# A second feed-forward's turned tokens in two buffers, and three normalized tiles in buffers of their own behind the relus

## The chip, the cores and the metric

The kernel runs on all 8 cores of one Trainium2 chip, two dies of four cores. Every core does the same work on one of 8 sequences of 4096 tokens, and the cores don't talk to each other. The time is in device microseconds (us) of the slowest core.

## The reference

Each sequence is 4096 x 1024 in float32. A feed-forward half step, an attention step and the same feed-forward half step again are added to it:

```python
x = x + 0.5 * ffn(layernorm(x)); x = x + attn(layernorm(x)); x = x + 0.5 * ffn(layernorm(x))

def ffn(x):                  # x_prev: the row before, zeros ahead of the first
    xr = mu_r * x + (1 - mu_r) * x_prev
    xk = mu_k * x + (1 - mu_k) * x_prev
    return sigmoid(xr @ W_r.T) * (square(relu(xk @ W_k.T)) @ W_v.T)

def attn(x):                 # causal, one head of 1024
    return softmax(mask((x @ W_q.T) @ (x @ W_k.T).T / 32)) @ (x @ W_v.T) @ W_o.T
```

(The reference scales by the square root of the last dimension, and its attention is over the whole width.)

## The kernel before

Tokens go in 32 tiles of 128 rows (`NT`) and 8 blocks of 512 (`NB`, four tiles each). All matmuls are bf16 and gather in the 8 banks of PSUM. The program of each engine is written out by hand and synchronised by semaphores. There are three stages.

The first feed-forward takes blocks n = 0 to 7. Each block has three kinds of products. Eight are of kind k (`mm_k`, L616, `xk` with `wk`); ScalarE evicts each with a relu (L1099) and squares it in place (L1101) into the tile `relu`. Four are of kind r (`mm_r`, L622, `xr` with `wr`), evicted by ScalarE with a sigmoid (`act_gate`, L1108). Four are of kind v (`mm_v`, L629, `relu` with `wv`), multiplied by the gate on VectorE (`dve_gate`, L922) and added to the tokens on GpSimd (`pool_add`, L508). `RV` is their order: r0 r1 v0 v1 r2 r3 v2 v3.

The attention stage runs `ORDER`, a list that each engine walks. S i is the scores of token tile i, O i its output, Q b the queries of block b. It goes from tile 31 down to tile 0. The products k, r and v of the second feed-forward's first block, n = 8, fill its end. The last entries are: S3, O6, S2, O5, S1, O4, S0, O3, k0, O2, k1, k2, O1, k3, k4, O0, k5, k6, k7, r0, r1, v0, v1, r2, r3, v2, v3. After O i, VectorE adds the output to the tokens in `x1` (L1015) and takes mean and variance (`dve_stats`, L838 to L842), GpSimd computes the scale (`pool_rstd`, L492 and L494, the tile `nb`), ScalarE normalizes into `xn3` (`act_norm3`, L1179, by way of L1077), and GpSimd stores the result in the HBM tensor `S_n3` (`pool_n3`, L585) and the tokens in `S_x2` (`pool_x2`, L576). `xn3` has two buffers, used in turn. So the normalization of tile i waits on `n3_st` until the store of tile i + 2 has landed:

```python
    def act_norm3(e, i):
        o = NT - 1 - i
        if o >= 2:
            e.wait_ge(n3_st[o % 2], 16 * (o // 2))
```

The second feed-forward takes blocks n = 8 to 15, which are token blocks 7 down to 0 (`BLK`). Its tokens come back by `sp_xnf` (L435), one DMA on SP's queue for each block: it reads 528 rows of `S_n3` and turns them on the way into the tile `xnf2`. VectorE takes the difference to the row before (`dve_diff`, L857) and mixes `xk` and `xr` from it (`dve_mix`, L866). `xnf2` is one buffer, so the load of block n waits until the `xr` of block n - 1 is mixed (L429). The first load, block 8, stands at S15 in SP's list; that of block 9 stands at the end of the list, behind the last load of `x1` (`sp_x1`, L423, tile 0). Behind it come the four loads of `x2`, the residual tokens of block 8 (`sp_x2`, L446). For later blocks the load of block n + 1 goes ahead of the four `x2` loads of block n.

SP's queue also carries the attention weights' turned copies (`sp_probs`, L411, from `pc` to `pT`). GpSimd's own DMA queue carries all stores. TensorE starts the products v of a block when all eight squares are done (`pe_v`, `sq_done`).

Of the kernel before, what the change touches and what calls it, by code (L numbers as in the profile page):

```python
# [17 lines left out]
PAD = 16  # L18
# [135 lines left out]
def build_program():  # L154
# [31 lines left out]
    def const(name, n, dt):  # L186
# [56 lines left out]
        "wv": at("wv2", 8192, BF16, aV + 16384),  # L243
        "r": [at(f"r2_{k}", 1024, F32, aK + 8192 + 4096 * k) for k in range(2)],
        "xk": at("xk2", 4096, BF16, aK + 24576),
        "xnf": at("xnf2", 8 * W, BF16, aK + 32768),
        "xr": [at("xr2_0", 4096, BF16, aK + 32768 + 8448), at("xr2_1", 4096, BF16, aK + 16384)],
        "relu": at("relu2", 4096, BF16, aK + 57344),
    }
    x2 = [at(f"x2_{k}", 1024, F32, aR + 4096 * k) for k in range(4)]  # L250

# [3 lines left out]
    def n2_buf(t):  # L255
        return xn2_last[t - NT + 4] if t >= NT - 4 else xn2[t % 2]

    def r_buf(n, m):
# [20 lines left out]
    kT_ld = [sem(f"kT_ld{k}") for k in range(2)]  # L279
    xnf_ld = sem("xnf_ld")  # L280
    bn_done = [sem(f"bn_done{k}") for k in range(3)]
    ag_done = [sem(f"ag_done{k}") for k in range(3)]
# [11 lines left out]
    x2_st = [sem(f"x2_st{k}") for k in range(4)]  # L294
    n3_st = [sem(f"n3_st{k}") for k in range(2)]
    x2_ld = [sem(f"x2_ld{k}") for k in range(4)]
    out_st = [sem(f"out_st{k}") for k in range(4)]
# [127 lines left out]
    def sp_xnf(e, n):  # L425

        b = BLK[n]
        if n > NB:
            e.wait_ge(xr_done, 8 * n)  # L429
        for t in range(4 * b - 1, 4 * b + 4):  # L430
            if t >= 0:
                e.wait_ge(n3_st[(NT - 1 - t) % 2], 16 * ((NT - 1 - t) // 2 + 1))
            else:
                e.wait_ge(zero_st, 16)
        e.dma_start_transpose(out=c3(F2["xnf"], W), in_=S_n3[S * b:S * b + W, :]).then_inc(xnf_ld, 16)  # L435

# [11 lines left out]
    def sp_attention(e):  # L448
        for what, i in ORDER:
            if what == "S":  # L450
                if i == 15:
                    wait_full(e, ("S", 16, 4))
                    sp_xnf(e, NB)
                sp_probs(e, i)
                if i >= NT - 4:
                    sp_x1(e, i)
            elif what == "O" and 3 <= i < NT - 1:
                sp_x1(e, i - 3)
        sp_xnf(e, NB + 1)
        for m in range(4):  # L460
            sp_x2(e, NB, m)

    def sp_ffn2(e):
        for n in range(NB + 1, 2 * NB):
            if n + 1 < 2 * NB:
                sp_xnf(e, n + 1)
            for m in range(4):
                sp_x2(e, n, m)
        last = 4 * BLK[2 * NB - 1]
        e.wait_ge(last_add, 1)  # L470
        e.dma_start(out=rows(out_hbm, last + 2), in_=x2[2][:]).then_inc(last_st, 16)
        for h in range(2):
            e.wait_ge(last_add, 2 + h)
            e.dma_start(out=rows(out_hbm, last + 3)[:, 512 * h:512 * h + 512],
                        in_=x2[3][:, 512 * h:512 * h + 512]).then_inc(last_st, 16)
        for m in range(4):
            e.wait_ge(out_st[m], 16 * (NB if m < 2 else NB - 1))
        e.wait_ge(last_st, 48)
# [103 lines left out]
    def pool_n3(e, i):  # L582
        o = NT - 1 - i
        e.wait_ge(nrm_done[2], o + 1)
        e.dma_start(out=S_n3[PAD + 128 * i:PAD + 128 * i + 128, :], in_=xn3[o % 2][:]).then_inc(n3_st[o % 2], 16)  # L585

    def pool_attention(e):
        for what, i in ORDER:
            if what == "O":
                pool_x2(e, i)  # L590
                if i < NT - 1:
                    pool_n3(e, i + 1)
                pool_rstd(e, 2, NT - 1 - i)
                if i == 0:
                    pool_n3(e, 0)
            elif what == "v":
                pool_add(e, NB, i)
# [255 lines left out]
    def dve_diff(e, n, lo, hi):  # L853

        F = ff(n)
        xf = c3(F["xnf"], W)
        e.tensor_sub(c3(F["xr"][n % 2])[:, lo:hi, :], xf[:, lo:hi, PAD:W],  # L857
                     xf[:, lo:hi, PAD - 1:W - 1]).then_inc(d_done, 1)

    def dve_mix(e, n, which, lo, hi):  # L860

        F = ff(n)
        xf = c3(F["xnf"], W)
        dst, o, done = (F["xk"], 8, xk_done) if which == "xk" else (F["xr"][n % 2], 0, xr_done)
# [31 lines left out]
    def dve_diff_all(e, n):  # L896
        if n == 1:
            for t in range(4, 8):
                wait_emptied(e, ("T", t))
        else:  # L900
            e.wait_ge(xnf_ld, 64 * (n - 1) if n < NB else 64 * (NB - 2) + 16 * (n - NB + 1))
        if n < NB and n >= 2 or n >= NB + 2:
# [272 lines left out]
    def act_norm3(e, i):  # L1175
        o = NT - 1 - i
        if o >= 2:
            e.wait_ge(n3_st[o % 2], 16 * (o // 2))
        act_norm(e, 2, o, x1[o % 4], xn3[o % 2])  # L1179

    def act_attention(e):
# [9 lines left out]
        for what, i in ORDER:  # L1191
# [6 lines left out]
            elif what == "O":  # L1198
                while late:
                    act_norm3(e, late.pop(0))  # L1200
                late.append(i)
            elif what == "k":
                act_relu(e, NB, i)
                while late:
                    act_norm3(e, late.pop(0))
            elif what == "r":
                act_gate(e, NB, i)
# [78 lines left out]
```

## Time and profile before

| | before |
|---|---|
| median of 3 runs | 1475.05 us (1474.59 to 1475.51) |
| the profiled execution | 1474.22 us |
| its span, slowest core (core 2) | 1472.7 us |
| spans of the 8 cores | 1465.2 to 1472.7 us |
| TensorE busy | 1419.1 us, 96% of the span |
| ScalarE, VectorE, GpSimd busy | 36%, 47%, 25% |
| chain that ended last | TensorE 89%, DMA 5%, VectorE 3%, GpSimd 2% |

The profile shows one execution. The span runs from the first to the last instruction of a core; the execution's time is 1.5 us longer than the slowest span. Busy time is the time in which an engine's instructions run; what it doesn't show is where the rest lies. The chain that ended last is followed back from the last instruction, at each step to what released it.

### The profile page before, as it was taken

What the parts mean: (1) busy time and instruction counts of PE and PEld (TensorE: products, weight loads), DVE (VectorE), ACT (ScalarE), POOL (GpSimd) and SP (SyncE); (2) the same over time, 40 slices, a digit from 0 to 9 for tenths busy, and PEclk for the clock granted to TensorE, in tenths of its full rate; (3) what the DMA queues carried; (4) which work ended last, traced back from release to release, by engine and by line L of the source; (5) the groups of instructions that cost most, each with busy time, mean ns of one, the idle gap of its engine ahead of it and who ended that gap; (6) DMA issues with size and microseconds to landing.
All of it is one profiled execution on the core that took longest, in us unless ns stands there. A gap on an engine that the chain in (4) does not pass through costs nothing.

```text
span 1472.7 us, 20478 instructions; the slowest of 8 cores (1465.2 to 1472.7 us)
## 1 busy us (share of the span) xinstructions
PE 1419.1 (96%) x6656; PEld 648.9 (44%) x6656; DVE 687.3 (47%) x1287; ACT 524.1 (36%) x852; POOL 370.5 (25%) x450
## 2 busy tenths in 40 slices
PE   5898999999999999999999999999999699999998
PEld 2333444444444444444444444444444244444443
DVE  6568888872300013433524434354456365444442
ACT  2454555454222324232322233332334333333322
POOL 4055554444400000001101101012223233333331
PEclk9899999999999999999999999999999899999999
DMA  8966665636750001443444525555589553454422
GB/s 143 203 138 144 155 164 142 159 87 133 159 95 0 1 0 26 96 125 84 90 94 94 127 66 126 107 127 131 118 171 239 122 149 125 130 144 144 144 98 75
DMA packets 205512, 172.12 MB, mean 117 GB/s; under 512 B 170448, under 2 KB 170448, under 8 KB 205408
## 3 DMA queue, kind: packets, MB, share of 16 engines
q1 hardware_dynamic: 179632, 92.05, 28.1%
q0 software_dynamic: 25312, 78.66, 20.4%
q8 instruction: 56, 0.92, 0.3%
q14 instruction: 48, 0.39, 0.1%
q10 hardware_dynamic: 464, 0.11, 0.0%
HBM read 92.38 MB, written 58.75 MB: 103 GB/s over the span
## 4 chain that ended last, share of the span: by engine, by line
PE 89%; DMA 5%; DVE 3%; POOL 2%; issue 1%; ACT 1%; SPq 0%; DVEq 0%; POOLq 0%; ACTq 0%
PE ps L778 15%; PE ps L797 15%; PE ps L629 15%; PE ps L622 13%; PE ps L616 12%; PE ps L766 8%; PE ps L754 8%; PE ps L741 4%; DMA wr<-wr 2%; DMA S_n<-xn 2%; DMA xs<-x 1%; DVE bn L838 1%; POOL xs L508 0%; DVE xk L866 0%; ACT xn L1077 0%
## 5 line engine op out<-in xcount | busy, mean ns | idle before, releaser
L629 PE MATMUL ps<-wv,relu 128*128 128x512 bf16 x1008 | 227.5, 385 | 18.4 <-issue 13.6
L622 PE MATMUL ps<-wr,xr 128*128 128x512 bf16 x1024 | 233.1, 386 | 10.0 <-DMA wr<-wr 5.5
L778 PE MATMUL ps<-K,Q 128*128 128x512 bf16 (+3 forms) x1152 | 233.1, 361 | 0.9 <-ACT Q L1195 0.9
L797 PE MATMUL ps<-V,pT 128*128 128x512 bf16 x1056 | 233.1, 379 | 0.0
L616 PE MATMUL ps<-xk,wk 128*128 128x512 bf16 x1024 | 226.8, 382 | 4.8 <-DVE xk L866 2.8
L1170 ACT ACTIVATE pc<-ps,nmax 128x512 bf16<-128x512 f32 (+1 forms) x144 | 93.6, 651 | 273.5 <-DVE nmax L989 187.8
L778 PEld LDWEIGHTS ps<-K,Q 128*128 128x128 bf16 x1152 | 110.5, 98 | 123.3 <-issue 1.4
L629 PEld LDWEIGHTS ps<-wv,relu 128*128 128x128 bf16 x1008 | 99.7, 99 | 141.6 <-issue 26.1
L622 PEld LDWEIGHTS ps<-wr,xr 128*128 128x128 bf16 x1024 | 100.8, 99 | 136.1 <-issue 20.0
L616 PEld LDWEIGHTS ps<-xk,wk 128*128 128x128 bf16 x1024 | 100.6, 98 | 127.9 <-issue 9.2
L922 DVE SCALAR_TENSOR_TENSOR r<-ps,r 128x1024 f32<-128x1024 f32 x63 | 76.5, 1221 | 172.2 <-PE ps L629 171.9
L797 PEld LDWEIGHTS ps<-V,pT 128*128 128x128 bf16 x1056 | 102.5, 98 | 120.7
L1108 ACT ACTIVATE r<-ps 128x1024 f32<-128x1024 f32 x64 | 65.0, 1020 | 208.5 <-PE ps L622 189.6
L576 POOL DMA_DIRECT2D S_x<-x x32 | 19.6, 612 | 451.8 <-DVE x L1015 451.3
L1015 DVE SCALAR_TENSOR_TENSOR x<-ps,linv,x 128x1024 f32<-128x1024 f32 x32 | 41.0, 1283 | 196.5 <-PE ps L797 196.0
L986 DVE TENSOR_REDUCE cmax<-ps 128x1 f32<-128x512 f32 (+1 forms) x144 | 93.0, 646 | 83.9 <-PE ps L778 76.7
L508 POOL TENSOR_TENSOR x<-x,r 128x1024 f32<-128x1024 f32 x30 | 82.7, 2756 | 188.4 <-DVE r L922 188.2
L492 POOL TENSOR_TENSOR rstd<-ve,half 128x1 f32<-128x1 f32 x96 | 68.4, 712 | 235.8 <-DVE ve L842 235.1
L1099 ACT ACTIVATE relu<-ps 128x512 bf16<-128x512 f32 x128 | 75.8, 592 | 129.9 <-PE ps L616 129.6
L866 DVE SCALAR_TENSOR_TENSOR xk<-xr,mu_sb,xnf 128x512 bf16<-128x512 bf16 x128 | 88.6, 760 | 61.9 <-PE ps L616 60.0
L866 DVE SCALAR_TENSOR_TENSOR xr<-xr,mu_sb,xnf 128x512 bf16<-128x512 bf16 x128 | 112.6, 942 | 1.6
L766 PE MATMUL ps<-K,A 128*128 128x512 bf16 x512 | 111.8, 379 | 0.2 <-ACT pc L1170 0.2
(62 smaller groups left out, 1128.7 us busy)
## 6 DMA issues: line engine op xcount, KB each, us to landing
x<-S_x SPq DMA_DIRECT2D x64, 512.0 KB, 3.9
xs<-x SPq DMA_DIRECT2D x32, 512.0 KB, 5.3
S_x<-xs POOLq DMA_DIRECT2D x32, 512.0 KB, 3.6
S_x<-x POOLq DMA_DIRECT2D x32, 512.0 KB, 4.4
out<-x POOLq DMA_DIRECT2D x30, 512.0 KB, 4.0
S_n<-xn POOLq DMA_DIRECT2D x32, 256.0 KB, 5.8
wk<-wk POOLq DMA_DIRECT2D x16, 256.0 KB, 5.8
wr<-wr POOLq DMA_DIRECT2D x16, 256.0 KB, 10.1
```

The source lines that it names most:

```text
L508: e.tensor_tensor(x[:], x[:], r_buf(n, m)[:], ALU.add).then_inc(add_done, 1)
L616: return e.matmul(bank(b), c3(F["wk"], 1024)[:, c, 128 * oc:128 * oc + 128], c3(F["xk"])[:, c, :], start=(c == 0), stop=(c == 7))
L622: t = e.matmul(bank(b + h), c3(F["xr"][n % 2])[:, c, 128 * m:128 * m + 128], c3(F["wr"], 1024)[:, c, 512 * h:512 * h + 512], start=(c == 0 ...
L629: t = e.matmul(bank(b + h), c3(F["relu"])[:, c, 128 * m:128 * m + 128], c3(F["wv"], 1024)[:, c, 512 * h:512 * h + 512], start=(c == 0), st ...
L754: i = e.matmul(bank(b + h), K[:, t // 4, c, 128 * (t % 4):128 * (t % 4) + 128], m3[:, c, 512 * h:512 * h + 512], start=(c == 0), stop=(c = ...
L766: t = e.matmul(bank(p), a3[:, c, 128 * oc:128 * oc + 128], K[:, b, c, :], start=(c == 0), stop=(c == 7))
L778: t = e.matmul(bank(p)[:, 0:w], q3[:, k, 128 * (i % 4):128 * (i % 4) + 128], K[:, c, k, 0:w], start=(k == 0), stop=(k == 7 and c < len(wid ...
L797: t = e.matmul(bank(p + h), c3(pT[g % RING], 128)[:, j, :], V[:, 4 * c + j, 512 * h:512 * h + 512], start=(a == 0 and j == 0), stop=(a == ...
L866: e.scalar_tensor_tensor(c3(dst)[:, c, :], c3(F["xr"][n % 2])[:, c, :], mu[:, o + c:o + c + 1], xf[:, c, PAD - 1:W - 1], ALU.mult, ALU.add ...
L922: e.scalar_tensor_tensor(r[:], v, 0.5, r[:], ALU.mult, ALU.mult).then_inc(h, 1)
L986: e.reduce_max(cmax[s][:, c:c + 1], bank(b)[:, 0:w], AX.X).then_inc(cm_done, 1)
L1170: e.activation(pc[g % RING][:, 0:w], bank(b)[:, 0:w], AF.Exp, bias=nmax[s][:, c:c + 1], scale=0.03125, accum_out=csum[s][:, c:c + 1]).then ...
```

## The change

It has four parts. First, `xnf2` becomes two buffers with a semaphore each, so that the load of block n waits for the `xr` of block n - 2; the tiles `r2`, `xr2_1` and `relu2` move to other places in SBUF to make room. Second, the load of block 9 stands at S11 of SP's list, and for later blocks the load of block n + 1 stands between the second and the third `x2` load of block n. Third, the normalized tiles 2, 1 and 0 have buffers of their own (`xn3_last`), so that their normalizations wait for no store; those of tiles 1 and 0 stand behind the eighth square, ahead of the first gate, and GpSimd stores them after its last scale. Fourth, SP's load of `x1` for tile 1 stands behind the turned weights of tile 0.

```diff
-        "r": [at(f"r2_{k}", 1024, F32, aK + 8192 + 4096 * k) for k in range(2)],
+        "r": [at(f"r2_{k}", 1024, F32, aR2 + 4096 * k) for k in range(2)],
         "xk": at("xk2", 4096, BF16, aK + 24576),
-        "xnf": at("xnf2", 8 * W, BF16, aK + 32768),
-        "xr": [at("xr2_0", 4096, BF16, aK + 32768 + 8448), at("xr2_1", 4096, BF16, aK + 16384)],
-        "relu": at("relu2", 4096, BF16, aK + 57344),
+        "xnf": [at(f"xnf2_{k}", 8 * W, BF16, aK + 32768 + 8448 * k) for k in range(2)],
+        "xr": [at("xr2_0", 4096, BF16, aK + 32768 + 16896), at("xr2_1", 4096, BF16, aK + 8192)],
+        "relu": at("relu2", 4096, BF16, aK + 16384),
     }
+    xn3_last = [at(f"xn3_{k + 2}", 1024, BF16, aK + 57856 + 2048 * k) for k in range(3)]
...
+    def n3_buf(o):
+        return xn3_last[o - NT + 3] if o >= NT - 3 else xn3[o % 2]
...
 def sp_xnf(e, n):
         b = BLK[n]
-        if n > NB:
-            e.wait_ge(xr_done, 8 * n)
+        if n > NB + 1:
+            e.wait_ge(xr_done, 8 * (n - 1))
         for t in range(4 * b - 1, 4 * b + 4):
-            if t >= 0:
+            if 0 <= t < 3:
+                e.wait_ge(n3_last_st, 48)
+            elif t >= 0:
...
-        e.dma_start_transpose(out=c3(F2["xnf"], W), in_=S_n3[S * b:S * b + W, :]).then_inc(xnf_ld, 16)
+        e.dma_start_transpose(out=c3(xnf_buf(n), W), in_=S_n3[S * b:S * b + W, :]).then_inc(xnf2_ld[n % 2], 16)
...
 def sp_attention(e):
                     sp_xnf(e, NB)
+                if i == 11:
+                    sp_xnf(e, NB + 1)
                 sp_probs(e, i)
                 if i >= NT - 4:
                     sp_x1(e, i)
-            elif what == "O" and 3 <= i < NT - 1:
+                if i == 0:
+                    sp_x1(e, 1)
+            elif what == "O" and 3 <= i < NT - 1 and i != 4:
                 sp_x1(e, i - 3)
-        sp_xnf(e, NB + 1)
         for m in range(4):
             sp_x2(e, NB, m)
 
     def sp_ffn2(e):
         for n in range(NB + 1, 2 * NB):
+            sp_x2(e, n, 0)
+            sp_x2(e, n, 1)
             if n + 1 < 2 * NB:
                 sp_xnf(e, n + 1)
-            for m in range(4):
-                sp_x2(e, n, m)
+            sp_x2(e, n, 2)
+            sp_x2(e, n, 3)
...
 def pool_attention(e):
                 pool_x2(e, i)
-                if i < NT - 1:
-                    pool_n3(e, i + 1)
-                pool_rstd(e, 2, NT - 1 - i)
                 if i == 0:
+                    pool_rstd(e, 2, NT - 1)
+                    pool_n3(e, 1)
                     pool_n3(e, 0)
+                else:
+                    if i < NT - 1:
+                        pool_n3(e, i + 1)
+                    pool_rstd(e, 2, NT - 1 - i)
...
 def act_norm3(e, i):
         o = NT - 1 - i
-        if o >= 2:
+        if 2 <= o < NT - 3:
             e.wait_ge(n3_st[o % 2], 16 * (o // 2))
-        act_norm(e, 2, o, x1[o % 4], xn3[o % 2])
+        act_norm(e, 2, o, x1[o % 4], n3_buf(o))
...
 def act_attention(e):
             elif what == "O":
-                while late:
+                while late and late[0] > 1:
                     act_norm3(e, late.pop(0))
                 late.append(i)
             elif what == "k":
                 act_relu(e, NB, i)
+                while late and late[0] > 1:
+                    act_norm3(e, late.pop(0))
+            elif what == "r":
                 while late:
                     act_norm3(e, late.pop(0))
-            elif what == "r":
                 act_gate(e, NB, i)
```

The instructions and their tiles on ScalarE, VectorE, GpSimd and SP stay the same in number; TensorE's list is the same in both. Three places show the moves. In the names, the last number is that of the tile; `xn3_0` is the buffer of even counts, `x1_2` the tokens of tile 1, `x1_3` those of tile 0.

ScalarE at the end of the attention stage, from the fifth relu of block 8 to its first gate. Before, each normalization stands among the relus:

```order
L1077 ACTIVATE xn3_0_164<-x1_2_162,nb2_62,rstd2_59 128x1024
L1099 ACTIVATE relu2_175<-ps0 128x512
L1101 ACTIVATE relu2_175<-relu2_175 128x512
L1099 ACTIVATE relu2_175<-ps0 128x512
L1101 ACTIVATE relu2_175<-relu2_175 128x512
L1077 ACTIVATE xn3_1_165<-x1_3_163,nb2_62,rstd2_59 128x1024
L1099 ACTIVATE relu2_175<-ps1 128x512
L1101 ACTIVATE relu2_175<-relu2_175 128x512
L1099 ACTIVATE relu2_175<-ps1 128x512
L1101 ACTIVATE relu2_175<-relu2_175 128x512
L1108 ACTIVATE r2_0_169<-ps2 128x1024
```

The same stretch now:

```order
L1121 ACTIVATE relu2_176<-ps0 128x512
L1123 ACTIVATE relu2_176<-relu2_176 128x512
L1121 ACTIVATE relu2_176<-ps0 128x512
L1123 ACTIVATE relu2_176<-relu2_176 128x512
L1121 ACTIVATE relu2_176<-ps1 128x512
L1123 ACTIVATE relu2_176<-relu2_176 128x512
L1121 ACTIVATE relu2_176<-ps1 128x512
L1123 ACTIVATE relu2_176<-relu2_176 128x512
L1099 ACTIVATE xn3_3_178<-x1_2_162,nb2_62,rstd2_59 128x1024
L1099 ACTIVATE xn3_4_179<-x1_3_163,nb2_62,rstd2_59 128x1024
L1130 ACTIVATE r2_0_169<-ps2 128x1024
```

The normalizations of tiles 1 and 0 have moved behind the eighth square, into buffers of their own.

SP's queue at S11, between the loads of `x1` for tiles 12 and 11. Before:

```order
L423 DMA x1_3_163<-S_x1 128x1024
L411 DMA_TRANSPOSE pT10_154<-pc10_138 128x4x128
L411 DMA_TRANSPOSE pT8_152<-pc8_136 128x4x128
L411 DMA_TRANSPOSE pT9_153<-pc9_137 128x4x128
L423 DMA x1_0_160<-S_x1 128x1024
```

Now:

```order
L432 DMA x1_3_163<-S_x1 128x1024
L446 DMA_TRANSPOSE xnf2_1_173<-S_n3 128x8x528
L420 DMA_TRANSPOSE pT10_154<-pc10_138 128x4x128
L420 DMA_TRANSPOSE pT8_152<-pc8_136 128x4x128
L420 DMA_TRANSPOSE pT9_153<-pc9_137 128x4x128
L432 DMA x1_0_160<-S_x1 128x1024
```

The load of block 9 has come ahead of the turned weights of tile 11.

SP's queue at the end of the attention stage, from the turned weights of tile 1 to the first loads for block 9. Before:

```order
L411 DMA_TRANSPOSE pT14_158<-pc14_142 128x2x128
L423 DMA x1_2_162<-S_x1 128x1024
L411 DMA_TRANSPOSE pT15_159<-pc15_143 128x1x128
L423 DMA x1_3_163<-S_x1 128x1024
L435 DMA_TRANSPOSE xnf2_172<-S_n3 128x8x528
L446 DMA x2_0_176<-S_x2 128x1024
L446 DMA x2_1_177<-S_x2 128x1024
L446 DMA x2_2_178<-S_x2 128x1024
L446 DMA x2_3_179<-S_x2 128x1024
L435 DMA_TRANSPOSE xnf2_172<-S_n3 128x8x528
L446 DMA x2_0_176<-S_x2 128x1024
L446 DMA x2_1_177<-S_x2 128x1024
```

Now:

```order
L420 DMA_TRANSPOSE pT14_158<-pc14_142 128x2x128
L420 DMA_TRANSPOSE pT15_159<-pc15_143 128x1x128
L432 DMA x1_2_162<-S_x1 128x1024
L432 DMA x1_3_163<-S_x1 128x1024
L457 DMA x2_0_180<-S_x2 128x1024
L457 DMA x2_1_181<-S_x2 128x1024
L457 DMA x2_2_182<-S_x2 128x1024
L457 DMA x2_3_183<-S_x2 128x1024
L457 DMA x2_0_180<-S_x2 128x1024
L457 DMA x2_1_181<-S_x2 128x1024
L446 DMA_TRANSPOSE xnf2_0_172<-S_n3 128x8x528
```

The load of block 9 is gone from the head of the `x2` loads, that of `x1` for tile 1 stands one place later, and the load of block 10 stands behind two `x2` loads.

## Rows read from the trace of the kernel before

**Rows 1.** Spans and granted clock of the cores.

```profile
core 1: 1465.2 us, clock 0.991
core 2: 1472.7 us, clock 0.987
...
core 5: 1467.9 us, clock 0.991
...
core 7: 1467.6 us, clock 0.989
```

**Rows 2.** Timeline, TensorE, core 2: start us, us, instructions, [idle before, releaser].

```profile
1130.57 3.61 PE L616 MATMUL ps<-xk,wk 128*128 128x512 bf16 x16 [2.08 <-ACT relu L1099]
1134.02 7.07 PE L622 MATMUL ps<-wr,xr 128*128 128x512 bf16 x32
1154.71 9.62 PE L629 MATMUL ps<-wv,relu 128*128 128x512 bf16 x32 [13.62 <-issue]
...
1177.98 13.98 PE L616 MATMUL ps<-xk,wk 128*128 128x512 bf16 x64
```

**Rows 3.** Chain that ended last, core 2: start us, us, what.

```profile
1117.79 6.81 DMA S_n<-xn
...
1126.54 19.58 DMA S_n<-xn
```

**Rows 4.** Timeline, ScalarE, core 2.

```profile
1128.70 1.24 ACT L1077 ACTIVATE xn<-x,nb,rstd 128x1024 bf16<-128x1024 f32 x1 [1.52 <-DMA S_n<-xn]
...
1146.26 1.24 ACT L1077 ACTIVATE xn<-x,nb,rstd 128x1024 bf16<-128x1024 f32 x1 [13.92 <-DMA S_n<-xn]
...
1152.87 0.63 ACT L1101 ACTIVATE relu<-relu 128x512 bf16<-128x512 bf16 x1
1153.52 1.28 ACT L1108 ACT_TABLE_LOAD   x1
```

**Rows 5.** Timeline, SP's queue, core 2, end of the attention stage.

```profile
1123.63 14.51 SPq L435 DMA_TRANSPOSE xnf<-S_n  x1
1138.29 3.61 SPq L446 DMA_DIRECT2D x<-S_x  x4
```

**Rows 6.** Windows, core 2: stretch, us, busy us of each engine, granted clock, DMA share, GB/s.

```profile
1154.00:1165.00 11.00, 10.29 (x36) 4.21 (x37) 1.78 (x2) 2.74 (x3) 2.34 (x1) 0.73 0.19 77
1164.00:1171.00 7.00, 7.00 (x34) 3.19 (x33) 6.37 (x4) 1.02 (x1) 5.64 (x4) 1.00 0.18 75
```

**Rows 7.** Timeline, TensorE, cores 1, 5, 7 in turn: first products v of block 8.

```profile
1147.14 9.73 PE L629 MATMUL ps<-wv,relu 128*128 128x512 bf16 x32 [6.35 <-issue]
...
1150.34 9.18 PE L629 MATMUL ps<-wv,relu 128*128 128x512 bf16 x32 [9.65 <-issue]
...
1149.29 9.72 PE L629 MATMUL ps<-wv,relu 128*128 128x512 bf16 x32 [7.95 <-issue]
```

**Rows 8.** Timeline, GpSimd, core 2: scale of tile 2, a store of block 9.

```profile
1127.85 0.26 POOL L494 TENSOR_SCALAR nb<-mv,rstd 128x1 f32<-128x1 f32 x1 [0.17 <-POOL rstd L492]
...
1212.18 0.57 POOL L513 DMA_DIRECT2D out<-x  x1 [0.76 <-POOL x L508]
```

**Rows 9.** Timeline, ScalarE, core 7: normalization of tile 2.

```profile
1128.94 1.24 ACT L1077 ACTIVATE xn<-x,nb,rstd 128x1024 bf16<-128x1024 f32 x1 [1.02 <-POOL nb L494]
```

**Rows 10.** Timeline, SP's queue, core 2, around S11.

```profile
999.24 0.32 SPq L423 DMA_DIRECT2D x<-S_x  x1
1011.73 3.87 SPq L411 DMA_TRANSPOSE pT<-pc  x3
```

**Rows 11.** All loads of L435, core 2: time from issue to landing.

```profile
DMA to landing us min/median/max: 8.9/10.3/26.6
```

**Rows 12.** Timeline, VectorE, core 2.

```profile
1168.06 7.22 DVE L866 SCALAR_TENSOR_TENSOR xk<-xr,mu_sb,xnf 128x512 bf16<-128x512 bf16 x8 [0.18 <-DVE xr L857]
...
1203.58 4.16 DVE L866 SCALAR_TENSOR_TENSOR xr<-xr,mu_sb,xnf 128x512 bf16<-128x512 bf16 x3
...
1233.52 5.40 DVE L866 SCALAR_TENSOR_TENSOR xk<-xr,mu_sb,xnf 128x512 bf16<-128x512 bf16 x8 [10.39 <-PE ps L616]
```

More of the change, by code:

```diff
@@ L256, in n2_buf, with xnf_buf @@
         return xn2_last[t - NT + 4] if t >= NT - 4 else xn2[t % 2]
+    def n3_buf(o):
+        return xn3_last[o - NT + 3] if o >= NT - 3 else xn3[o % 2]
+    def xnf_buf(n):
+        return F1["xnf"] if n < NB else F2["xnf"][n % 2]
     def r_buf(n, m):
@@ L280, in build_program @@
     xnf_ld = sem("xnf_ld")
+    xnf2_ld = [sem(f"xnf2_ld{k}") for k in range(2)]
     bn_done = [sem(f"bn_done{k}") for k in range(3)]
@@ L295, in build_program @@
     n3_st = [sem(f"n3_st{k}") for k in range(2)]
+    n3_last_st = sem("n3_last_st")
     x2_ld = [sem(f"x2_ld{k}") for k in range(4)]
@@ L584, in pool_n3 @@
         e.wait_ge(nrm_done[2], o + 1)
-        e.dma_start(out=S_n3[PAD + 128 * i:PAD + 128 * i + 128, :], in_=xn3[o % 2][:]).then_inc(n3_st[o % 2], 16)
+        h = n3_last_st if i < 3 else n3_st[o % 2]
+        e.dma_start(out=S_n3[PAD + 128 * i:PAD + 128 * i + 128, :], in_=n3_buf(o)[:]).then_inc(h, 16)
     def pool_attention(e):
@@ L855, in dve_diff @@
         F = ff(n)
-        xf = c3(F["xnf"], W)
+        xf = c3(xnf_buf(n), W)
         e.tensor_sub(c3(F["xr"][n % 2])[:, lo:hi, :], xf[:, lo:hi, PAD:W],
@@ L862, in dve_mix @@
         F = ff(n)
-        xf = c3(F["xnf"], W)
+        xf = c3(xnf_buf(n), W)
         dst, o, done = (F["xk"], 8, xk_done) if which == "xk" else (F["xr"][n % 2], 0, xr_done)
@@ L899, in dve_diff_all @@
                 wait_emptied(e, ("T", t))
+        elif n < NB:
+            e.wait_ge(xnf_ld, 64 * (n - 1))
         else:
-            e.wait_ge(xnf_ld, 64 * (n - 1) if n < NB else 64 * (NB - 2) + 16 * (n - NB + 1))
+            e.wait_ge(xnf2_ld[n % 2], 16 * ((n - NB) // 2 + 1))
         if n < NB and n >= 2 or n >= NB + 2:
```

## The prediction

> **What bounds the kernel now.** I read the page first: TensorE is busy in 96% of the span, and its slices are full except at the start, at the very end and in the one from 1141 to 1178 us. So only time that TensorE stands still, or runs slowly, can be won. Then I read the spans of the cores, since the slowest one is the result: core 2 ends at 1472.7 us, cores 1, 5 and 7 at 1465.2, 1467.9 and 1467.6 [rows 1]. Then the timeline of TensorE on core 2 over the weak slice [rows 2]. It shows three losses in a row. The products k6 and k7 of block 8 start 2.08 us late, behind a relu. The products r0 and r1 run from 1134.02 to 1141.1 us, and then the engine is idle for 13.62 us, until v0 starts at 1154.71. And v0 with v1 takes 9.62 us where the 32 matmuls ahead of them took 7.07. The granted clock was 0.73 in the stretch that holds v0 and v1, and 1.00 in the next [rows 6]; TensorE had just been idle for 13.62 us. So the second loss, 2.55 us, hangs on the first.
>
> What held v0? It needs eight squares, and the eighth began at 1152.87 us and took 0.63 [rows 4]; v0 followed. ScalarE was late because the normalization of tile 1, which stands between the fourth and the fifth relu, began at 1146.26 after a wait of 13.92 us for a store of `S_n3` [rows 4]. The chain of waits names that store: tile 3's, issued at 1126.54, took 19.58 us to land, while that of tile 5, issued at 1117.79, took 6.81 [rows 3]. Between the two, at 1123.63, SP issued the turning load of block 9, and the issue alone took 14.51 us [rows 5]. So the reader is to see one chain: turning load, late store, blocked buffer of `xn3`, ScalarE, squares, v0.
>
> **The change part by part.** Own buffers and a later place for tiles 1 and 0: no normalization then stands between the third relu and the eighth square, and those left ahead of it (tiles 3 and 2) wait at most for tile 5's store, which is issued 5.8 us before the turning load was. On core 2, k7 ends at 1134.2 (1130.57 and 3.61, [rows 2]). A relu and a square behind it cost some 1.3 us (twice the 0.63 of [rows 4], an estimate), so the eighth square is done near 1136, 5 us before r1 ends. The 13.62 us go whole, and with them the 2.55 us of slow matmuls.
>
> Tile 2's own buffer: its normalization started at 1128.70 after 1.52 us of waiting for a store [rows 4]. Its scale was ready at 1128.1 (1127.85 and 0.26, [rows 8]), so it starts about 0.5 us earlier, and relu 2, k6 and k7 with it. On core 7 the same normalization waited for the scale, not the store [rows 9]: nothing to win there. The rest of the 2.08 us stays, as tile 3 still waits for tile 5's store.
>
> Two normalizations between the eighth square and the first gate: 2 x 1.24 us and the table load's 1.28 [rows 4] put the first sigmoid near 1139.8, while r0 and r1 have their banks until r2 and r3 need them, 7 us behind r1's end. This costs nothing; the cover is v0 and v1. GpSimd stores the two tiles behind them; only block 15's load reads them, so nobody waits.
>
> The load of block 9 at S11: SP issued the `x1` load of tile 12 at 999.24 and the turned weights of tile 11 at 1011.73 [rows 10], so it was idle for some 12 us between. Loads of this kind land in 8.9 us at best, 10.3 in the middle and 26.6 at worst [rows 11]. The middle one lies inside the hole. The worst would put the weights of tile 11 some 15 us late, and they are used only behind the outputs of tiles 14, 13 and 12, the scores of tiles 10 to 8 and the queries of block 1. I take 0, with the same 0 as upper end. Block 9's tokens then lie ready well before VectorE reaches them.
>
> The `x2` loads of block 8 move up: they were issued from 1138.29 [rows 5] and now follow the last `x1` load, near 1123.6, where the turning load was. They are 2 MB beside the stores of GpSimd's queue. Tile 5's store landed at 1124.6 [rows 3], so 1 us of it at most lies beside them, as it lay beside the turning load. I take 0; if that last microsecond took twice as long, it is 1 us.
>
> The Trainium skill ("DMA: Bandwidth & Descriptors", section on issuing engines not being separate DMA queues) says that transfers from any engine interleave on the same 16 DMA engines. By that rule these loads take from the stores' share, against the change, and the sum would be 1 us higher, 1459.5 us. The 19.58 us of a GpSimd store beside an SP load agree with it.
>
> VectorE's lead for block 9: its `xk` took 7.22 us from 1168.06 [rows 12], done at 1175.3, and k of block 9 started at 1177.98 [rows 2]; both follow the end of v1, so the 2.7 us stay. I take 0. If all eight mixes took what the slowest row of that kind shows (4.16 us for three, 1.39 each, [rows 12]), `xk` would take 11.1, and 1.2 us would be lost.
>
> Two buffers for blocks 10 to 15: VectorE had these early enough. Its `xk` of block 11 at 1233.52 had waited 10.39 us for TensorE, not for tokens [rows 12]. Gain 0, cost below. The moved `x1` load and the new places in SBUF: 0, as the O1 addition that uses it comes 5 us later.
>
> **The sum, core by core.** The idle time and the slow matmuls (over 7.07) are, on core 2, 13.62 + 2.55 = 16.2; core 1, 6.35 + 2.66 = 9.0; core 5, 9.65 + 2.11 = 11.8; core 7, 7.95 + 2.65 = 10.6 [rows 2, 7]. Taken from the spans: core 2 ends at 1456.5, less 0.5 for tile 2, 1456.0; core 1 at 1456.2; core 5 at 1456.1; core 7 at 1457.0. The other four repeat the pattern and, by the same sum, end lower. So the slowest core wins 16 us but the result only 1472.7 - 1457.0 = 15.7. The profiled execution was 1474.22 us, 1.5 over its span: 1457.0 + 1.5 = **1458.5 us**. That execution lies 0.8 under the median of the runs, 1475.05; I add nothing for that, since four cores share the end within 1 us and the median may fall on any.
>
> **The rivals.** (1) Another transfer takes the turning load's place. If the four `x2` loads hold up tile 5's store as the turning load held up tile 3's, tile 3's normalization, then relus 1 and 2, then k6 start late by up to 19.58 - 6.81 = 12.8 us. The time would lie between 1459.5 and 1471, near 1465 for half of it. For it: the same queue and place, and transfers that share engines. Against it: SP reaches them only when tile 5's store is nearly in. (The rule of the Trainium skill named above is what would bring this about.)
>
> (2) No change, near 1474: the stall is held by something that the edit doesn't touch, for example v0 waiting on a gate, or a core that never had the gap. Against: every core that I read shows the idle stretch at this place [rows 2, 7], and v0 starts right behind the last square.
>
> (3) Slower: SP now waits, in every block, for two output stores before it may issue the next turning load. GpSimd issues the second one of block 9 at 1212.18 [rows 8]; some 5 us to land puts the load of block 11 at 1217 and its landing at 1227 in the middle case, 1244 in the worst [rows 11]. VectorE's `xk` of that block waits for TensorE until 1233.52 and takes 5.40 [rows 12]; k of block 11 comes two blocks of some 41 us after that of block 9, near 1261. So the load is free to land until about 1253. It decides only beyond: with six such loads, each would have to be late by 16 / 6 = 2.7 us beyond that point to eat the gain, thus 39 us from issue to landing. At 45 us each the time would be 1458.5 + 6 x 9 = 1512. The longest in the rows is 26.6.
>
> **How the numbers follow.** The forecast's own case gets 0.82: from 1458.5 down by the runs' spread (0.9 between the slowest and fastest of three runs) and by the rest of the wait at k6 (1.6), to 1456.0; up by the same spread, 1 for the store and 1.2 for VectorE, to 1461.6. Rival 1 gets 0.12, rivals 2 and 3 0.03 each. To hold 8 in 10 the range needs the low end of rival 1 too: 1456.0 to 1463.0. A measurement of this kernel tells some 0.2%, 3 us, from no change. Faster than 1472.1: 0.82 + 0.12 = 0.94. Within: 0.03. Slower: 0.03.
>
> **What would show it.** In the profile of the changed kernel, TensorE should go from r1 into v0 without idle time, at the clock 1.00, with the 7.07 us of other such groups; k6 should still start 1 to 2 us late. ScalarE should show eight relus and squares, then two normalizations, then the table load, and no wait for a store behind tile 3's. SP should show the turning load of block 9 near 1000 us, in its hole, and the weights of tile 11 still at 1012. If v0 still waits, or k6 waits over 4 us, or k of a block from 9 on waits for VectorE, the step named there was wrong.

## The result and the profile after

The changed kernel took **1458.28 us** (median of five runs, 1457.11 to 1483.35); the kernel before, beside it, 1475.51 (1474.59 to 1754.54). The ratio is 0.9886, with a 95% interval of 0.987 to 0.9903. Predicted were 1458.5 us, between 1456.0 and 1463.0. The profiled execution took 1458.36 us, with a slowest span of 1456.8 us on core 6. In some executions (1483.35 above, and most of those in the comparisons of e5 to e12) some of the cores ran at a mean granted clock of 0.81 to 0.98; there only cores at 0.985 or more are compared, and they, or an execution in which all cores are such, are called undisturbed.

Where the time came from shows in the timeline of TensorE on core 6, at the place of [rows 2, 7] (a number in brackets is the idle time ahead of a row, with what ended it):

```profile
1127.80 1.67 PE L636 MATMUL ps<-xk,wk 128*128 128x512 bf16 x7 [1.27 <-ACT relu L1121]
1131.05 3.61 PE L636 MATMUL ps<-xk,wk 128*128 128x512 bf16 x16 [1.57 <-ACT relu L1121]
1134.50 7.07 PE L642 MATMUL ps<-wr,xr 128*128 128x512 bf16 x31
1141.40 7.07 PE L649 MATMUL ps<-wv,relu 128*128 128x512 bf16 x32
1148.31 7.07 PE L642 MATMUL ps<-wr,xr 128*128 128x512 bf16 x31
1155.22 7.07 PE L649 MATMUL ps<-wv,relu 128*128 128x512 bf16 x31
1162.12 3.19 PE L636 MATMUL ps<-xk,wk 128*128 128x512 bf16 x14
```

The fourth row carries no idle time, and its 32 matmuls take 7.07 us, where core 2 showed 13.62 idle and 9.62 before. No core has idle time ahead of v0 any more. From the start of r0 to the first product k of block 9 every core now takes 27.62 or 27.63 us, where it took 36.8 to 45.0 before. What is left stands ahead of that, at k5 and k6, which wait for relus. The stretch from 1141 to 1149 us ran at the clock 1.00 (windows, core 6, to be read beside [rows 6]):

```profile
1141.00:1149.00 8.00, 8.00 (x39) 3.64 (x38) 1.64 (x2) 2.27 (x3) 2.61 (x2) 1.00 0.30 119
```

ScalarE on core 6 (timeline) shows the new order, to be set against [rows 4, 9]:

```profile
1125.72 1.24 ACT L1099 ACTIVATE xn<-x,nb,rstd 128x1024 bf16<-128x1024 f32 x1 [3.41 <-DMA S_n<-xn]
...
1129.18 1.24 ACT L1099 ACTIVATE xn<-x,nb,rstd 128x1024 bf16<-128x1024 f32 x1 [1.02 <-POOL nb L510]
...
1137.03 0.63 ACT L1123 ACTIVATE relu<-relu 128x512 bf16<-128x512 bf16 x1
1137.57 2.47 ACT L1099 ACTIVATE xn<-x,nb,rstd 128x1024 bf16<-128x1024 f32 x2
1140.05 1.28 ACT L1130 ACT_TABLE_LOAD   x1
1141.35 1.94 ACT L1130 ACTIVATE r<-ps 128x1024 f32<-128x1024 f32 x2
```

Tile 3 still waits 3.41 us for a store, tile 2 for its scale alone. The eighth square ends at 1137.66 (1137.03 + 0.63), 3.7 us before v0 starts, and the two late normalizations wait for nothing.

SP's queue, core 6, S11 and the end of the attention stage ([rows 5, 10] before), then the landing of all loads of L446 ([rows 11]) and the store of tile 5 in the chain ([rows 3]):

```profile
999.66 5.35 SPq L446 DMA_TRANSPOSE xnf<-S_n  x1
1011.52 3.87 SPq L420 DMA_TRANSPOSE pT<-pc  x3
...
1119.61 5.90 SPq L432 DMA_DIRECT2D x<-S_x  x2
1125.65 34.73 SPq L457 DMA_DIRECT2D x<-S_x  x6
```

```profile
DMA to landing us min/median/max: 7.4/8.6/9.9
```

```profile
1117.58 8.00 DMA S_n<-xn
```

At S11 the load took 5.35 us of SP's issue time, and the weights of tile 11 still went out at 1011.5. No load of this kind now takes more than 9.9 us to land on core 6, and none more than 13.2 on any core; before, the slowest took 26.6 on core 2 and 28.0 on any.

### The profile page after: what moved, and what is told of

Same layout as the page of the kernel before. It is cut to its first block, busy times and chain, and to the rows that moved or that the text cites. A ratio compares the mean times of both kernels' runs of the same rounds, so it can differ in the third digit from the quotient of the medians.

```text
span 1456.8 us, 20342 instructions; the slowest of 8 cores (1451.0 to 1456.8 us)
## 1 busy us (share of the span) xinstructions
PE 1404.7 (96%) x6524; PEld 646.9 (44%) x6656; DVE 687.9 (47%) x1287; ACT 524.3 (36%) x852; POOL 362.7 (25%) x450
## 4 chain that ended last, share of the span: by engine, by line
PE 90%; DMA 4%; DVE 3%; POOL 2%; issue 2%; ACT 0%; SPq 0%; DVEq 0%; POOLq 0%; ACTq 0%
PE ps L798 15%; PE ps L817 15%; PE ps L649 14%; PE ps L642 14%; PE ps L636 13%; PE ps L774 8%; PE ps L786 8%; PE ps L761 4%; DMA wr<-wr 2%; DMA xs<-x 1%; DVE bn L858 1%; DMA S_n<-xn 1%; POOL xs L524 0%; DVE xk L886 0%; POOL rstd L508 0%
## 5 line engine op out<-in xcount | busy, mean ns | idle before, releaser
L642 PE MATMUL ps<-wr,xr 128*128 128x512 bf16 x1001 | 227.5, 381 | 12.6 <-DMA wr<-wr 7.2
L649 PE MATMUL ps<-wv,relu 128*128 128x512 bf16 x988 | 223.6, 382 | 8.2 <-DVE r L944 7.2
L649 PEld LDWEIGHTS ps<-wv,relu 128*128 128x128 bf16 x1008 | 99.0, 98 | 128.3 <-issue 11.1
L524 POOL TENSOR_TENSOR x<-x,r 128x1024 f32<-128x1024 f32 x30 | 74.7, 2490 | 191.6 <-DVE r L944 191.4
L774 PE MATMUL ps<-M,K 128*128 128x512 bf16 x502 | 110.1, 379 | 0.5
```

Of the source, the lines that this page charges most:

```text
L642: t = e.matmul(bank(b + h), c3(F["xr"][n % 2])[:, c, 128 * m:128 * m + 128], c3(F["wr"], 1024)[:, c, 512 * h:512 * h + 512], start=(c == 0 ...
L649: t = e.matmul(bank(b + h), c3(F["relu"])[:, c, 128 * m:128 * m + 128], c3(F["wv"], 1024)[:, c, 512 * h:512 * h + 512], start=(c == 0), st ...
L774: i = e.matmul(bank(b + h), K[:, t // 4, c, 128 * (t % 4):128 * (t % 4) + 128], m3[:, c, 512 * h:512 * h + 512], start=(c == 0), stop=(c = ...
```

## The experiments

All runs are of eight cores. Where nothing else is said, the ratio is to the kernel before, run beside it on the same chip.

**e1: own buffers and the late place alone.** The kernel before, with the third part of the change; the load of block 9 stays behind the last `x1` load, with one `xnf2`.

```diff
+    xn3_last = [at(f"xn3_{k + 2}", 1024, BF16, aK + 49408 + 2048 * k) for k in range(3)]
...
-        if o >= 2:
+        if 2 <= o < NT - 3:
...
-                while late:
+                while late and late[0] > 1:
...
```

> The kernel before with only the own buffers of tiles 2, 1 and 0 and their normalizations of tiles 1 and 0 behind the eighth square; the turning load of block 9 stays behind the last x1 load, and its tile stays one buffer. My theory (the load hurts only through the store that ScalarE waits for): no idle time ahead of v0. The load lands near 1150 us, 1 to 2 us after VectorE wants it, inside the 2.7 us that xk of block 9 has in hand: 1458 to 1460.5 us. Rival (the load itself must leave that place): the store is late as before, ScalarE's work moves but block 9's tokens are late, TensorE waits for xk of block 9 and 5 us or more of the gain are lost: 1463 to 1470 us.

Measured: 1460.88 us (1459.44 to 1462.01) against 1472.11, ratio 0.9925 (0.9908 to 0.9941). No core has idle time ahead of v0. But five cores now wait for `xk` of block 9. Core 2, TensorE and then VectorE (timelines), and the load in the chain of waits:

```profile
1161.51 15.66 PE L627 MATMUL ps<-xk,wk 128*128 128x512 bf16 x63 [2.30 <-DVE xk L877]
```

```profile
1149.27 2.30 DVE L868 TENSOR_TENSOR xr<-xnf 128x4096 bf16<-128x4096 bf16 x1 [2.53 <-DMA xnf<-S_n]
1151.76 9.50 DVE L877 SCALAR_TENSOR_TENSOR xk<-xr,mu_sb,xnf 128x512 bf16<-128x512 bf16 x8 [0.18 <-DVE xr L868]
```

```profile
1121.40 27.78 DMA xnf<-S_n
```

With v0 no longer late, the load in its old place is late for its own reader: it lands at 1149.2. And `xk` takes 9.50 us instead of 7.22 ([rows 12]). The products k behind it took 15.66 us, not 13.98 ([rows 2]). The time lies 0.4 us above what the theory allowed and under the rival's 1463: no idle time ahead of v0, as the theory had it, and a late load, as the rival had it.

**e2: the load moved, without own buffers.** The changed kernel, with the third part taken out, thus the other three parts together.

```diff
-        return xn3_last[o - NT + 3] if o >= NT - 3 else xn3[o % 2]
+        return xn3[o % 2]
...
-                while late and late[0] > 1:
+                while late:
...
```

> The changed kernel without the own buffers: the turned tokens in two buffers and the load at S11, but tiles 2, 1 and 0 normalized into the two shared buffers, among the relus, as before. My theory (the stall is the late store): tile 3's store then lands in 7 to 12 us and not 19.6, so tile 1 is normalized at 1133.5 to 1138.5; two normalizations and four relus behind it take 7.3 us, so v0 waits 0 to 5 us, and beyond 3 us of idle time it also pays some 2 us of slow matmuls: 1459 to 1466 us. Rival (moving the load is the whole gain): 1457.5 to 1458.8 us, with no idle time ahead of v0. Rival (the four x2 loads take the turning load's place and hold the store up as much): 1470 us or more.

Measured: 1463.81 us (1462.5 to 1466.17), ratio 0.9944 (0.9928 to 0.996). Five cores stand still ahead of v0, for 0.67 to 5.14 us, and three do not. Core 3 was the slowest. TensorE, then ScalarE, then GpSimd, which issues the store of tile 3 (timelines), then the store of tile 2 (chain of waits):

```profile
1128.26 5.30 PE L631 MATMUL ps<-xk,wk 128*128 128x512 bf16 x16 [2.47 <-ACT relu L1116]
...
1144.97 9.36 PE L644 MATMUL ps<-wv,relu 128*128 128x512 bf16 x32 [4.50 <-issue]
```

```profile
1135.83 1.24 ACT L1094 ACTIVATE xn<-x,nb,rstd 128x1024 bf16<-128x1024 f32 x1 [5.79 <-DMA S_n<-xn]
```

```profile
1123.03 0.55 POOL L600 DMA_DIRECT2D S_n<-xn  x1 [0.63 <-ACT xn L1094]
```

```profile
1128.20 11.77 DMA S_n<-xn
```

The normalization of tile 1, at 1135.83, waits 5.79 us for tile 3's store. That store was issued at 1123.03 and took 12.7 us to land with the turning load gone, still more than the 6.81 of tile 5's in the kernel before and less than the 19.58 of tile 3's there ([rows 3]). Tile 2's store took 11.77 us and held the next normalization for another 0.62. The loads that run beside them now are those of `x2`. The Trainium skill ("DMA: Bandwidth & Descriptors", section "Issuing engines are not separate DMA queues") has transfers of all engines interleave on the same 16 DMA engines; the 12.7 agrees. So the own buffers (e1) and the rest of the change (e2) take away much of the same wait: apart they gave 11.2 and 8.3 us, 19.5 in sum, but together no more than 14.8 to 17.2 (1471.62 to 1456.83 with e12, undisturbed medians; 1475.51 to 1458.28 with the result). In e3, all of the change but the late place, they gave 13.6 beside the very same runs.

**e3: own buffers, the old place.** The changed kernel, with the normalizations of tiles 1 and 0 back among the relus and GpSimd's stores back in their old order.

```diff
-                while late and late[0] > 1:
+                while late:
                     act_norm3(e, late.pop(0))
                 late.append(i)
             elif what == "k":
                 act_relu(e, NB, i)
-                while late and late[0] > 1:
+                while late:
                     act_norm3(e, late.pop(0))
             elif what == "r":
-                while late:
-                    act_norm3(e, late.pop(0))
                 act_gate(e, NB, i)
...
```

> The changed kernel with the own buffers, but the normalizations of tiles 1 and 0 back among the relus, behind the fourth and the sixth, and GpSimd's stores back in their old order. My theory (the wait for the store is what costs, the place little): tile 1 waits only for its scale (near 1132), tile 0 for its own, which hangs on the x1 load of tile 0; where that load is some 4 us late the seventh relu starts near 1140 and v0 1 to 2 us late: 1458 to 1460.5 us. Rival (the place behind the relus matters as much as the buffers): idle time of 3 us and more ahead of v0 on the slowest cores, 1462 us or more.

Measured: 1458.5 us (1456.48 to 1459.68), ratio 0.9905 (0.9889 to 0.992). Four cores keep 0.88 to 2.66 us of idle time ahead of v0. On core 6 that begins with VectorE, which waits for the `x1` load of tile 0; ScalarE then waits for the scale made from it, with the last squares behind (timelines of the two):

```profile
1131.00 1.28 DVE L1034 SCALAR_TENSOR_TENSOR x<-ps,linv,x 128x1024 f32<-128x1024 f32 x1 [2.62 <-DMA x<-S_x]
```

```profile
1135.55 1.24 ACT L1096 ACTIVATE xn<-x,nb,rstd 128x1024 bf16<-128x1024 f32 x1 [2.28 <-POOL nb L510]
```

So the buffers do most, and the late place covers this second wait; what it is worth in time was not shown, as the changed kernel did not run beside e3.

**e4: the load back at the end.** The changed kernel, with block 9's load again behind the last `x1` load; both buffers of `xnf2` stay.

```diff
-                if i == 11:
-                    sp_xnf(e, NB + 1)
...
+        sp_xnf(e, NB + 1)
         for m in range(4):
```

> The changed kernel with the turning load of block 9 back behind the last x1 load, all else as changed. My theory: ScalarE waits for no store behind tile 3's, so v0 starts without idle time; the load lands near 1150 us, 1 to 2 us after VectorE wants it, inside the 2.7 us in hand: 1458 to 1460 us, and stores of 15 us and more are seen that nobody waits for. Rival (the load at S11 is needed): TensorE waits 3 us or more for xk of block 9, 1462 us or more.

Measured: 1463.61 us (1460.49 to 1465.99), ratio 0.994 (0.992 to 0.9959). My theory missed: the load at S11 is needed. Core 6: TensorE, then VectorE, then GpSimd (timelines), then the load (chain of waits):

```profile
1162.87 15.32 PE L635 MATMUL ps<-xk,wk 128*128 128x512 bf16 x64 [5.81 <-DVE xk L885]
```

```profile
1150.64 2.30 DVE L876 TENSOR_TENSOR xr<-xnf 128x4096 bf16<-128x4096 bf16 x1 [6.05 <-DMA xnf<-S_n]
1153.12 9.49 DVE L885 SCALAR_TENSOR_TENSOR xk<-xr,mu_sb,xnf 128x512 bf16<-128x512 bf16 x8 [0.18 <-DVE xr L876]
```

```profile
1151.77 3.37 POOL L523 TENSOR_TENSOR x<-x,r 128x1024 f32<-128x1024 f32 x1 [15.87 <-DMA x<-S_x]
...
1156.38 2.35 POOL L523 TENSOR_TENSOR x<-x,r 128x1024 f32<-128x1024 f32 x1
```

```profile
1120.11 30.44 DMA xnf<-S_n
```

One late load does two things. It lands 30.44 us after its issue, so VectorE starts 6.05 us late. And the `x2` loads behind it on SP come late, so GpSimd's first add waits 15.87 us for them; it and the next fall onto `xk`, which takes 9.49 us. Six cores wait for `xk`, for up to 7.75 us; the two that don't, 0 and 2, are those on which the load held SP's queue shortest (7.38 and 10.62 us).

**e5 and e10: the price of the idle time.** The changed kernel, with a wait of TensorE that gives v0 idle time back and nothing else; e10 is the same kernel on another chip.

```diff
+                e.wait_ge(n3_last_st, 48)
```

> The changed kernel, in which v0 of block 8 also waits for the last three normalized tiles to be stored. This gives TensorE back a stretch of idle time at the old place and nothing else: no buffer, load or other engine's order is touched. The price of the idle time by itself: if only idle time and the slow matmuls behind it counted (my theory), v0 should stand still for some 5 to 6 us on each core and v0 with v1 take about 8.7 to 9.6 us rather than 7.07, and the span should grow by the sum of the two, 7 to 8 us: about 1465 to 1466 us. Rival: the idle time of before cost more or less than its length (work behind it catches up, or falls behind further): the time grows by under 5 us (below 1463) or by over 10 us (above 1468) although the idle time is as long.

> The kernel in which v0 of block 8 waits for the last three stores, again, on another chip, since the first comparison was disturbed. On the undisturbed cores of that execution v0 stood still for 3.7 to 6.8 us and then took 8.75 to 10.02 us, and these cores ended at 1456.5 to 1461.8 us, where those of the changed kernel beside it ended at 1448.2 to 1454.1. So the expectation is now 1464 to 1467 us, 6 to 9 us above the changed kernel; idle time and slow matmuls together count one to one. Rival: the difference lies under 4 us or over 12.

Measured on core 6 in e10, TensorE (timeline) and the clock (windows):

```profile
1142.20 8.75 PE L649 MATMUL ps<-wv,relu 128*128 128x512 bf16 x32 [3.75 <-issue]
```

```profile
1140.00:1150.00 10.00, 7.80 (x29) 3.27 (x30) 1.22 (x1) 0.05 (x1) 0.95 (x1) 0.83 0.01 2
1150.00:1160.00 10.00, 9.95 (x47) 4.54 (x47) 8.75 (x8) 2.05 (x2) 6.59 (x4) 1.00 0.42 156
```

The granted clock was 0.83 in the stretch that holds the idle time's end and v0 with v1, and 1.00 in the next. On the six undisturbed cores, idle time and slow matmuls (over 7.07) came to 5.0 to 8.0 us, 6.8 in the mean; on those of e5 to 5.4 to 9.4, 7.2 in the mean. The undisturbed spans of e10, over all its executions (42), have a mean of 1458.1 us; those of the changed kernel beside it (e12, 44) 1451.7: 6.4 us. The undisturbed executions had medians of 1462.62 and 1456.83, 5.8 apart. In e5, which has no undisturbed execution, the means were 1459.3 (18 spans) and 1451.6 (e9, 24 spans), 7.7 apart. So it counts about one to one, with a little less idle time in e10 than I had put in; its 1462.62 lies under the 1464 that I expected.

**e6, e11 and e13: four tiles behind the relus.** The changed kernel, with tile 3's row in a buffer of its own too, and all four normalizations behind the eighth square. All three runs are of one kernel.

```diff
-    xn3_last = [at(f"xn3_{k + 2}", 1024, BF16, aK + 57856 + 2048 * k) for k in range(3)]
+    xn3_last = [at(f"xn3_{k + 2}", 1024, BF16, aK + 57856 + 2048 * k if k < 3 else aK) for k in range(4)]
...
-                while late and late[0] > 1:
+                while late and late[0] > 3:
                     act_norm3(e, late.pop(0))
                 late.append(i)
             elif what == "k":
                 act_relu(e, NB, i)
-                while late and late[0] > 1:
-                    act_norm3(e, late.pop(0))
...
```

> The changed kernel, with tile 3's normalized row in a buffer of its own as well, and the normalizations of the tiles 3, 2, 1 and 0 all behind the eighth square; GpSimd stores the four at the end. My theory (k6 and k7 start 1 to 3 us late because two normalizations still stand between the relus, one behind a store and one behind its scale): the idle time ahead of k6 and inside k7, 1.3 to 2.8 us by core, goes, and the time falls to 1456 to 1457.5 us. Four normalizations ahead of the first gate put the first sigmoid near 1141, still ahead of r2 and r3's need of the banks. Rival: k6 waits for the relus themselves (ScalarE's order of products, not the normalizations): the idle time stays and the time is that of the changed kernel within 0.5 us; or the later gates now hold r2, and it is 1 to 3 us above it.

> The kernel with four tiles in own buffers and four normalizations behind the eighth square, again, since the first comparison was disturbed. There TensorE showed no idle time at k6 and k7 any more, and the undisturbed cores ended at 1446.7 to 1452.2 us against 1448.2 to 1454.1. Expected: 1455.5 to 1457.5 us, 1 to 2.5 us below the changed kernel beside it. Rival: equal to it within 0.5 us, since another core or a later wait sets the end.

> The kernel with four tiles in own buffers and four normalizations behind the eighth square, a third time, alone: in two comparisons on disturbed chips its undisturbed cores ended at 1450.4 us in the mean, against 1451.6 for the changed kernel. Expected: 1454.5 to 1457.5 us, a ratio to the kernel before of 0.9865 to 0.9885, thus 1 to 2 us below the changed kernel, which is the idle time at k6 and k7. Rival: 1458 or more, no better than the changed kernel.

Measured in e13: **1454.8 us** (median, with 1454.03 to 1456.8 in the undisturbed executions) against 1474.73, ratio 0.9875 (0.9854 to 0.9895), within what was expected. On no core does TensorE's timeline show idle time between 1105 and 1175 us. Core 6, TensorE, then ScalarE (timelines):

```profile
1125.75 5.13 PE L634 MATMUL ps<-xk,wk 128*128 128x512 bf16 x23
1130.72 7.07 PE L640 MATMUL ps<-wr,xr 128*128 128x512 bf16 x31
1137.62 7.07 PE L647 MATMUL ps<-wv,relu 128*128 128x512 bf16 x32
```

```profile
1131.67 0.63 ACT L1121 ACTIVATE relu<-relu 128x512 bf16<-128x512 bf16 x1
1132.20 4.62 ACT L1097 ACTIVATE xn<-x,nb,rstd 128x1024 bf16<-128x1024 f32 x4
1136.84 1.28 ACT L1128 ACT_TABLE_LOAD   x1
1138.13 1.94 ACT L1128 ACTIVATE r<-ps 128x1024 f32<-128x1024 f32 x2
```

It is faster than the kernel before. That it beats the changed kernel too is likely, not certain: the intervals of the two ratios overlap, but the mean of the undisturbed spans was 1.2 us below that of the changed kernel in both comparisons that held the two (1450.4 of 28 spans against 1451.6 in e6; 1450.5 of 36 against 1451.7 in e11). e6's two undisturbed executions took 1454.71 and 1457.9 us; e11 gives no such time to set against its expectation.

**e7, with e9 as its reference: the late `x1` load.** The changed kernel in which SP holds the `x2` loads until the `x1` load of tile 0 has landed, and loads `x1` of tile 1 in its old place.

```diff
-                if i == 0:
-                    sp_x1(e, 1)
-            elif what == "O" and 3 <= i < NT - 1 and i != 4:
+            elif what == "O" and 3 <= i < NT - 1:
                 sp_x1(e, i - 3)
+        e.wait_ge(x1_ld[3], 16 * (NT // 4))
```

> The changed kernel, with SP's six loads of block 8's second half held until the x1 load of tile 0 has landed, and the x1 load of tile 1 issued ahead of the turned weights of tile 0, as before the change. It asks why VectorE now waits 4.09 us for the x1 load of tile 0. My theory: these loads share the DMA engines with the 2 MB that moved up behind them; held back, VectorE's wait falls under 1 us, and the time stays within 1 us of the changed kernel's, since the wait was covered. Rival: the x1 load comes late because of the stores or of SP's queue ahead of it: the wait stays over 3 us. Second rival: the held loads now come too late for the second half of block 8: over 3 us longer, with waits of VectorE for x behind 1145 us.

> The changed kernel itself, beside the three others on the same chip: 1457 to 1460 us, v0 without idle time, and k6 and k7 standing still for 1 to 3 us in all on the slower cores. Where another core ends last than in its first profile, the cores' ends differ by the execution, not by the change.

> The changed kernel beside the two others, as their reference: 1457 to 1460 us, with idle time of 1 to 3 us at k6 and k7 on the slower cores.

The wait in question, of VectorE for the tokens of tile 0 (timeline, changed kernel, core 6):

```profile
1134.23 1.28 DVE L1037 SCALAR_TENSOR_TENSOR x<-ps,linv,x 128x1024 f32<-128x1024 f32 x1 [4.09 <-DMA x<-S_x]
```

Inconclusive. In e7 the wait is 0 to 1.66 us on the undisturbed cores, but in the changed kernel beside it (e9) it was only 0 to 1.76. The 4.09 did not come back, so its cause stays open. The time is the same: undisturbed means of 1452.0 (20 spans) and 1451.6. The changed kernel itself gave 1457.49 us in its undisturbed execution in e9, and 1455.45 to 1456.95 in three in e12.

## Why the prediction was right, and where it was not

**The idle time and slow matmuls at v0.** Right: both went on all eight cores, and e5 with e10 shows that they count about one to one. e1 and e2 bear out the chain behind it (turning load, late store, blocked buffer, ScalarE): take away either the buffer's wait or the load beside the store and most of it goes.

**The eighth square.** Mis-sized and covered. It was put near 1136, a relu and a square (1.3 us) behind k7's end at 1134.2. On core 6 k7 ended at 1134.66 and the eighth square 3.0 us behind it: ScalarE still had a row of relus and squares to do back to back, at 1.2 us a pair, because the normalizations of tiles 3 and 2 had held them. The first sigmoid came at 1141.35, not 1139.8, for the same reason. Of the 5 us of cover ahead of v0, 3.7 were left.

**Tile 2's own buffer, k5 and k6.** As said, in kind: tile 2 no longer waits for a store, tile 3 does (3.41 us on core 6), and TensorE stands still ahead of k5 and k6 for 0.7 to 2.8 us on seven cores, 2.84 on core 6, where 1 to 2 were expected ahead of k6. e13 shows that this rest goes when the four normalizations stand behind the relus.

**The load at S11.** The 0 us at S11 held. Here the expectation of e4 failed, not a term of the sum: I had taken the buffers to be enough. The prediction did have block 9's tokens "ready well before VectorE reaches them", but it did not say that without the new place the 2.7 us of VectorE's lead would be overrun. In e4 TensorE waits up to 7.75 us for `xk`. With the change the lead on core 6 is 2.7 us again, from `xk`'s end at 1159.42 to 1162.12:

```profile
1152.20 7.22 DVE L886 SCALAR_TENSOR_TENSOR xk<-xr,mu_sb,xnf 128x512 bf16<-128x512 bf16 x8 [0.18 <-DVE xr L877]
```

**The `x2` loads and rival 1.** On core 6 the loads went out at 1125.65, and tile 5's store had landed at 1125.58: they did not delay it. Its 8.00 us, 1.2 over the 6.81 of before, lie beside other transfers; the term allowed 1. The rival's mechanism is borne out: in e9, the changed kernel, the slowest store of `S_n3` between 1118 and 1145 us took 10.4 to 12.6 us by core, and in e7 beside it, whose `x2` loads go out later, 6.7 to 8.3 (undisturbed cores). But in the changed kernel it meets the stores of tiles 3 and 2, for which no normalization waits any more; in e2 one does.

**Two buffers for the later blocks, and rival 3.** The gain of 0 holds: from the first product k of block 9 to the end every core took 294.7 to 295.0 us, before and after. The rival's wait exists: on core 6 VectorE now waits five times for turning loads, 16.4 us in all, the first at block 10. But `xk` still ends up waiting for TensorE (VectorE, core 6):

```profile
1168.26 2.52 DVE L877 TENSOR_TENSOR xr<-xnf 128x4096 bf16<-128x4096 bf16 x1 [1.07 <-DMA xnf<-S_n]
1176.22 5.39 DVE L886 SCALAR_TENSOR_TENSOR xk<-xr,mu_sb,xnf 128x512 bf16<-128x512 bf16 x8 [5.43 <-PE ps L636]
```

**The moved `x1` load.** The 0 held on the time, but its reason, an addition that "comes 5 us later", did not: on core 6 VectorE waited 1.02 us for tile 1's tokens, and on seven cores for tile 0's, up to 4.09 us (before: on five cores, up to 1.66). The late place of the last normalization covered it, as e3 shows: with the old place such a wait reaches v0.

**The sum, core by core.** This step missed, and its total did not show it. Core 7 was to end at 1457.0 and ended at 1451.0; core 2 at 1456.0, and ended at 1452.8. The slowest was core 6, at 1456.8, where the same sum gives 1453.2 (1470.2 - 15.45 - 1.59). The gain at v0 was right on each core; what failed is that the sum took the time at which a core reaches r0 from the one execution before. Core 7 began r0 at 1128.71, where it had begun at 1134.26; core 2 at 1130.16 and not 1134.02; core 6 at 1134.50 and not 1130.70. On all eight cores these shifts, from 5.55 us earlier to 4.36 later and 0.6 earlier in the mean, are the misses within 0.7 us. Which core ends last differs from one execution to the next: in the four undisturbed ones of the result it was core 6, 5, 4 and 7. A gain taken core by core from one execution tells the size of the win, some 16 us, but not which core will be last; that the maximum came out within 0.2 us was in part luck.

## What to carry to other kernels

When a wait is taken away, ask of every reader downstream how much of its lead came from that very wait: here the load that caused the stall was also late for its own user, and only showed it once the stall was gone (e1, e4). Two edits that break one chain at two places don't add up; try each alone to see which is needed and which only helps. And take work that nobody waits for out from between the instructions that feed the bottleneck, all of it (e13, where the gain over the changed kernel is likely but not certain), instead of only the part that waited longest.

## What the hardware showed that I had not expected

Behind longer idle time the slow matmuls did not cost more. Behind 3.3 to 15.6 us of it v0 and v1 took 8.6 to 10.0 us on all undisturbed cores of these runs: 10.02 behind 4.42 (e5, core 5), 9.36 behind 4.50 (e2, core 3), 8.71 behind 15.57 (before, core 3). At 2.4 to 2.7 us it went either way (e3, TensorE on cores 4 and 6 in turn); on core 4 the granted clock was 0.50 from 1141 to 1144 us, the lower of its two levels (1.2 and 2.4 GHz), and 1.00 from 1147 to 1150:

```profile
1141.15 8.66 PE L646 MATMUL ps<-wv,relu 128*128 128x512 bf16 x32 [2.41 <-issue]
...
1140.40 7.07 PE L646 MATMUL ps<-wv,relu 128*128 128x512 bf16 x32 [2.66 <-issue]
```

VectorE's mixes seem hardly to move while GpSimd's adds ran. The eight take 5.39 us alone. In the changed kernel GpSimd's add runs until 1154.23, which is 2.03 us into `xk`, and `xk` takes 7.22, thus 1.8 more. In e1 the adds cover 4.4 us of it (1150.51 to 1153.77 and 1155.02 to 1157.38, core 2), and it takes 9.50, thus 4.1 more. In the changed kernel the delay falls on one mix: the longest of the eight takes 2.58 us, the median one 0.74. GpSimd's add waits likewise: it began at 1150.16, while VectorE's difference ran until 1152.02, and took 4.07 us, not 2.35. The Trainium skill ("SBUF — State Buffer", section "Who interferes with whom") has a VectorE instruction with two SBUF inputs contend with a GpSimd instruction that reads SBUF, as its second input comes through a read interface that the two share; the added times agree. The prediction's worst case for the mixes, 11.1 us, came from three mixes that took 4.16 us from 1203.58 on; in that trace GpSimd's add ran from 1203.88 to 1206.52.

A turning load held SP's queue for 5.2 to 7.3 us at S11, by core, but for 7.4 to 23.6 at the end of the attention stage in e4 (13.3 to 20.3 in e1), and the loads behind it on that queue went out as much later: on core 6 of e4 the `x2` loads at 1139.99, after 19.73 us of it.
